# A state-space block with local attention on eight cores: a new order of all engines' calls, bias products in four groups, late loads in one place, another instruction for a floor

### What does this kernel compute?

```python
mod = (silu(c) @ wmod).reshape(B, 6, 1, -1)          # sa, ca, ga, sb, cb, gb; ga, gb kept away from zero
h = layernorm(x) * (1 + ca) + sa
x = x + ga * mamba(h)          # in-projection, 4-tap convolution, silu, 16 states, gate, out-projection
h = layernorm(x) * (1 + cb) + sb
x = x + gb * transformer(h)    # two layers

# mamba, for each of 16 states n:   state = exp(delta * A[n]) * state + delta * B[n] * u;   y += C[n] * state
# one layer of the transformer:
h = shift_token(x);  q, k, v = split(h @ wqkv)       # 8 heads of 64
q = l2norm(q) * q_scale;  k = l2norm(k) * k_scale;  q, k = rotary_xpos(q, k)
x = x + local_attention(q, k, v) @ wo                # windows of 64, each with the one before it
h = layernorm(shift_token(x)) * ln_g + ln_b
a, g = split(h @ w1 + b1)
x = x + (a * gelu(g)) @ w2 + b2
```

### What does the change do?

All the lists of calls get a new order. The loop of the second stage is turned: in VectorE's list the shift, the first rotations and the first square sums of a later item, and the residual of the next one, stand at the end of a slot instead of the beginning of the following one, with one maximum moved ahead of the last residual and the square sums moved behind the residual. `bias_rows` is called four times, for a layer and a half each, and counts on a semaphore of its own. The late loads are issued together behind the fourth row of C, no longer one or two behind each row from the seventh on. The floor under the sums of squares is made by a scalar_tensor_tensor with the sum itself as second operand.

```diff
@@ sync
-                        if pair * STATE + n >= 6:
-                            for dst, src in itertools.islice(late, 1 if pair == 0 and n < 12 else 2):
+                        if pair * STATE + n == ROWS - 1:
+                            for dst, src in late:
                                 sp.dma_start(dst, src).then_inc(s_late, 16)
@@ scalar
             head_rank(0, 1)
-            high_part(wqkv_whole, wqkv, 0)
             head_softplus(0, 0, range(HALVES))
...
             act.preload_act_table_set("silu_and_others")
+            high_part(wqkv_whole, wqkv, 0)
             head_silu(1, 1)
...
@@ vector, norm_sums
-                dve.tensor_scalar(ssm[t][:, :], ss[t][:, :], SUM_FLOOR, None, ALU.max).then_inc(ssm_done, 1)
+                dve.scalar_tensor_tensor(ssm[t][:, :], ss[t][:, :], SUM_FLOOR, ss[t][:, :],
+                                         ALU.max, ALU.max).then_inc(ssm_done, 1)
@@ vector, scans of the second pair
             scan(1, 3)
-            add_bias()
             scan(1, 4)
             scan(1, 5)
-            tail_gate(0)
+            add_bias()
             scan(1, 6)
             scan(1, 7)
+            tail_gate(0)
...
@@ vector, loop over slots
-                if b >= 0 and has(b + 3):
-                    shift_in(b + 3)
-                if b >= 0 and has(b + 2):
-                    rotate(b + 2, 0, 0)
-                    rotate(b + 2, 0, 1)
-                    norm_sums(b + 2, 0)
-                if b >= 0 and has(b):
-                    residual(b)
                 if b >= 0 and has(b + 1):
                     maxima(b + 1, 1, 0)
                     maxima(b + 1, 1, 1)
...
                 if has(b):
                     mid_rows(b, 0)
+                if has(b + 2):
+                    maxima(b + 2, 0, 0)
+                if has(b):
                     mid_rows(b, 1)
                 if has(b + 2):
-                    maxima(b + 2, 0, 0)
-                if has(b + 1):
-                    normalise(b + 1, 1, 0)
+                    maxima(b + 2, 0, 1)
                 if has(b):
                     mid_rows(b, 2)
                 if has(b + 1):
+                    normalise(b + 1, 1, 0)
                     normalise(b + 1, 1, 1)
                 if has(b):
                     residual_out(b)
-                if has(b + 2):
-                    maxima(b + 2, 0, 1)
+                if has(b + 4):
+                    shift_in(b + 4)
+                if has(b + 3):
+                    rotate(b + 3, 0, 0)
+                    rotate(b + 3, 0, 1)
+                if has(b + 1):
+                    residual(b + 1)
+                if has(b + 3):
+                    norm_sums(b + 3, 0)
@@ tensor
-            def bias_rows():
-
-
-                pe.wait_ge(s_late, ALL_LATE)
-                pe.wait_ge(pos_done[1], 2 * PAIRS)
-                for layer in range(DEPTH):
-                    for s in range(2):
...
+            def bias_rows(layer, s):
+
+                if layer == 0 and s == 0:
+                    pe.wait_ge(s_late, ALL_LATE)
+                    pe.wait_ge(pos_done[1], 2 * PAIRS)
+                    pe.wait_ge(duT_done, 3)
+                for j, (at, m) in enumerate(HID_BLOCKS):
+                    col = 2 * ((layer * 2 + s) * 3 + j)
+                    last = pe.matmul(pA[0:m, col:col + 2], w1_whole[layer][:, s * HID + at:s * HID + at + m],
+                                     ln_b[:, :], start=True, stop=True)
+                last.then_inc(b1_rows, 1)
...
             turn_du(1, 1)
+            bias_rows(0, 0)
+            bias_rows(0, 1)
+            spread_product(1, 0)
             reduce_state(0, 12)
-            spread_product(1, 0)
             spread_product(1, 1)
             reduce_state(0, 13)
             reduce_state(0, 14)
+            spread_product(1, 2)
+            bias_rows(1, 0)
             reduce_state(0, 15)
-            spread_product(1, 2)
             spread_product(1, 3)
-            bias_rows()
+            bias_rows(1, 1)
+            spread_product(1, 4)
             reduce_state(1, 0)
-            spread_product(1, 4)
             spread_product(1, 5)
...
```

More of the change, by code:

```diff
@@ L174, in block_kernel @@
         s_late = sem("s_late")
+        b1_rows = sem("b1_rows")
         s_cast = sem("s_cast")
@@ L644, in _ @@
             make_table(1, 0)
+            make_table(1, 1)
             head_delta(0, 0, 0)
@@ L665, in _ @@
             head_delta(1, 1, 0)
+            weigh(0, 11)
             head_delta(1, 1, 1)
-            weigh(0, 11)
+            spread_b(1, 0)
             weigh(0, 12)
-            spread_b(1, 0)
             weigh(0, 13)
@@ L720, in _ @@
                     newton(b + 1, 0)
+                if b >= 0 and has(b + 1):
+                    scale_key(b + 1, 0)
+                    add_rotated(b + 1, 1, 0)
+                if b >= 0 and has(b - 1):
+                    norm_rest(b - 1)
+                if b >= 0 and has(b + 1):
+                    add_rotated(b + 1, 1, 1)
+                    newton(b + 1, 1)
+                    scale_key(b + 1, 1)
         @block.scalar
@@ L1065, in _ @@
             decay(0, 9)
+            keep_b(1)
             decay(0, 10)
-            keep_b(1)
             decay(0, 11)
             head_rank(1, 1)
+            keep_x(1)
             decay(0, 12)
@@ L1103, in _ @@
             squares(0, 0, 0)
+            squares(0, 0, 1)
             shift_first(1)
-            squares(0, 0, 1)
             squares(0, 1, 0)
             squares(0, 1, 1)
+            keep_y(LAST)
+            keep_v(0, 0)
             norms(0, 0)
-            keep_y(LAST)
             keep_query(0, 0)
-            keep_v(0, 0)
+            squares(1, 0, 0)
             keep_v(0, 1)
[L1113 to L1116, removed]
             keep_key(0, 0)
             keep_query(0, 1)
+            squares(1, 0, 1)
+            norms(0, 1)
+            tail_square(LAST)
             tail_rstd(LAST)
+            exps(0, 0, 0)
             norms(1, 0)
             keep_key(0, 1)
-            exps(0, 0, 0)
+            squares(1, 1, 0)
             exps(0, 0, 1)
-            squares(1, 1, 0)
             squares(1, 1, 1)
@@ L1129, in _ @@
             keep_query(1, 0)
-            norms(1, 1)
             keep_v(1, 0)
             keep_v(1, 1)
+            norms(1, 1)
             for b in SLOTS:
-                if b >= 1 and has(b - 2):
-                    gelu_rows(b - 2, 2)
-                    act.preload_act_table_set("natural_log_exp_and_others")
[L1137 to L1175, removed]
-                if b >= 0 and has(b):
-                    keep_heads(b, 0)
-                if b >= 0 and has(b + 1):
-                    keep_query(b + 1, 1)
@@ new lines, in _ @@
+                if b >= 0 and has(b + 2):
+                    squares(b + 2, 0, 1)
+                if b >= 0 and has(b + 1):
+                    exps(b + 1, 0, 1)
+                    keep_key(b + 1, 1)
+                if b >= 0 and has_out(b - 1):
+                    keep_out(b - 1)
+                if b >= 0 and has(b + 2):
+                    squares(b + 2, 1, 0)
+                    norms(b + 2, 0)
+                if b >= 0 and has(b):
+                    norm_square(b)
+                if b >= 0 and has(b + 1):
+                    exps(b + 1, 1, 0)
@@ new lines, in _ @@
+                if b >= 0 and has(b):
+                    norm_rstd(b)
+                if b >= 0 and has(b + 2):
+                    squares(b + 2, 1, 1)
+                    keep_key(b + 2, 0)
+                if b >= 0 and has(b + 1):
+                    exps(b + 1, 1, 1)
+                if b >= 0 and has(b + 2):
+                    keep_query(b + 2, 0)
+                    keep_v(b + 2, 0)
+                    keep_v(b + 2, 1)
+                    norms(b + 2, 1)
+                if b >= 0 and has(b):
+                    act.preload_act_table_set("gelu_and_others")
@@ new lines, in _ @@
+                if has(b):
+                    gelu_rows(b, 0)
+                    gelu_rows(b, 1)
+                if has(b + 2):
+                    keep_query(b + 2, 1)
+                if has(b + 1):
+                    keep_heads(b + 1, 0)
+                if has(b):
+                    gelu_rows(b, 2)
+                    act.preload_act_table_set("natural_log_exp_and_others")
+                if has(b + 2):
+                    exps(b + 2, 0, 0)
+                if has(b + 3):
+                    squares(b + 3, 0, 0)
@@ L1181, in _ @@
+                if has(b + 1):
+                    keep_heads(b + 1, 1)
         @block.vector
@@ L1522, in _ @@
             scan(0, 2)
+            head_norm(1, 1)
             scan(0, 3)
-            head_norm(1, 1)
             scan(0, 4)
+            head_conv(1, 1, 0, 1)
+            head_conv(1, 1, 1, 1)
             scan(0, 5)
-            head_conv(1, 1, 0, 1)
             head_conv(1, 1, 0, 2)
-            head_conv(1, 1, 1, 1)
+            head_conv(1, 1, 1, 2)
             head_conv(1, 1, 0, 3)
```

(102 more changed lines are left out.)

75 lines of the change are left out of this document (34 added, 41 removed).

### What did one profiled run look like?

How to read it: one execution, slowest core, us unless ns; L and a number is a source line. 1 busy time by engine, 2 the same in 40 slices (tenths; PEclk the granted TensorE clock), 3 DMA queues, 4 the chain that set the end, 5 groups by cost and what they waited for, 6 DMA issues and landing times.

```text
span 338.9 us, 11035 instructions; the slowest of 8 cores (329.9 to 338.9 us)
## 1 busy us (share of the span) xinstructions
PE 306.3 (90%) x4449; PEld 247.3 (73%) x4449; DVE 272.9 (81%) x465; ACT 248.8 (73%) x497; POOL 196.1 (58%) x238
## 2 busy tenths in 40 slices
PE   8899979997799979698999999999999999997984
PEld 6677757586699777465677878877778778786863
DVE  0667995799968999979999799797997988975712
ACT  2699973894556717378688979979799798897743
POOL 4038995799696999863856365364462762630000
PEclk9999997999959979989999999999999999999999
DMA  6744383432322232000000000000000000000000
GB/s 138 178 171 125 42 190 69 110 92 70 95 78 81 80 82 66 0 1 3 2 1 2 3 3 2 0 2 3 1 2 2 1 2 4 17 3 16 2 15 16
DMA packets 15186, 15.00 MB, mean 44 GB/s; under 512 B 5393, under 2 KB 10111, under 8 KB 15135
## 3 DMA queue, kind: packets, MB, share of 16 engines
q1 hardware_dynamic: 14535, 14.03, 16.0%
q0 software_dynamic: 304, 0.13, 0.3%
q10 hardware_dynamic: 296, 0.13, 0.1%
HBM read 13.83 MB, written 0.59 MB: 43 GB/s over the span
## 4 chain that ended last, share of the span: by engine, by line
PE 49%; DVE 17%; issue 17%; ACT 14%; POOL 1%; DVEq 0%; POOLq 0%; ACTq 0%
PE dbu L1805 7%; PE bank L1870 6%; PE bank L1836 5%; DVE hst L1271 4%; PE dbu L1910 4%; PE dbu L2095 4%; PE bank L2011 3%; ACT pr L973 3%; DVE rot_b L1366 2%; PE bank L2077 2%; DVE rot_a L1361 2%; ACT vs L964 2%; DVE ss L1377 2%; ACT L1172 2%; PE bank L2038 1%
## 5 line engine op out<-in xcount | busy, mean ns | idle before, releaser
L560 POOL TENSOR_TENSOR hst<-hst,cs 128x1024 f32<-128x1024 f32 x30 | 74.7, 2513 | 10.1 <-DVE hst L1271 6.8
L1271 DVE TENSOR_TENSOR_SCAN hst<-dA,dbu 128x1024 f32<-128x1024 f32 x32 | 71.6, 2272 | 10.6 <-PE dbu L1805 6.5
L747 ACT ACTIVATE dA<-delta,a_neg 128x510 f32<-128x510 f32 x64 | 42.0, 711 | 13.9 <-DVE hst L1271 13.9
L605 POOL TENSOR_TENSOR rot_a<-rot_a,rot_b 128x512 f32<-128x512 f32 x32 | 40.6, 1281 | 16.8 <-DVE rot_b L1366 16.0
L973 ACT ACTIVATE pr<-dbu,nb,rn 128x128 f32<-128x128 f32 x128 | 48.2, 466 | 2.8 <-DVE nb L1393 1.7
L1870 PE MATMUL bank<-wqkv,hT 128*128 128x512 f32 x144 | 47.0, 437 | 2.5 <-DVE rot_b L1366 1.7
L1836 PE MATMUL bank<-ident,hst 128*128 128x128 f32 x256 | 35.9, 292 | 1.7 <-POOL hst L560 1.7
L1836 PEld LDWEIGHTS bank<-ident,hst 128*128 128x128 f32 x256 | 30.7, 150 | 6.2 <-POOL hst L560 3.0
L1870 PEld LDWEIGHTS bank<-wqkv,hT 128*128 128x128 f32 x144 | 24.8, 192 | 7.7 <-issue 3.0
L1870 PE MATMUL bank<-hf,w 128*128 128x256 f32 (+1 forms) x144 | 22.8, 293 | 4.8 <-DVE mid L1438 3.9
L1805 PE MATMUL dbu<-wmod,cv 64*64 64x64 f32 x1024 | 20.3, 238 | 5.7 <-DVE hst L1271 2.9
(11 more groups left out here) (196 smaller groups left out, 694.2 us busy)
## 6 DMA issues: line engine op xcount, KB each, us to landing
cs<-c_scratch SPq DMA_DIRECT2D x32, 256.0 KB, 3.5
wqkv_whole<-in_wqkv SPq DMA_DIRECT2D x2, 768.0 KB, 6.9
w_whole<-in_w SPq DMA_DIRECT2D x2, 341.0 KB
wo<-in_wo SPq DMA_DIRECT2D x1, 512.0 KB
out<-so SPq DMA_DIRECT2D x4, 128.0 KB, 1.8
xin<-in_x SPq DMA_DIRECT2D x2, 128.0 KB, 3.8
w_in<-in_W_in SPq DMA_DIRECT2D x1, 256.0 KB, 6.3
wmod<-in_wmod SPq DMA_DIRECT2D x1, 256.0 KB, 4.8
```

The lines of the kernel that those rows point to most:

```text
L560: pool.tensor_tensor(tile, tile, seqs(cs[g % ROWS][:, :]).unsqueeze(2).broadcast_to([128, 2, HALVES, SEQ]), ALU.mult).then_inc(hc_done, 1)
L605: pool.tensor_tensor(rot_a[t][:, c, :], rot_a[t][:, c, :], rot_b[t][:, c, :], ALU.add).then_inc(add_done, 1)
L747: last = act.activation(dA[r][:, :, k, 1:], seqs(delta[pair][:, k, :])[:, :, 1:], ACT.Exp, scale=a_neg[:, k, n:n + 1])
L1271: dve.tensor_tensor_scan(hst[n % RING][:, :, :, :].rearrange("p b k s -> p (b k s)"), dA[g % DECAYS][:, :, :, :].rearrange("p b k s -> p ( ...
```

### How long did it take before?

| what | value |
|---|---|
| time, median of 3 runs | 340.28 us (339.51 to 343.38) |
| the profiled execution's own time | 340.66 us |
| its span on the slowest core (core 3) | 338.9 us |
| spans of the eight cores | 329.9 to 338.9 us |
| TensorE matmul busy | 306.3 us, 90% |
| TensorE weight load busy | 247.3 us, 73% |
| VectorE busy | 272.9 us, 81% |
| ScalarE busy | 248.8 us, 73% |
| GpSimd busy | 196.1 us, 58% |
| chain of work that ended last | PE 49%, DVE 17%, issue 17%, ACT 14%, POOL 1% |

### What was expected?

TensorE's 20.8 us a step was taken to bound the transformer's gain. From 340.3 us, 7 us for seven steps and 3 us for the scans gave 330.3 us; forecast 330.5 us, range 324 to 337.5 us.

### Did it help?

The kernel now needs 1.0% less time.

| what | before | after |
|---|---|---|
| median of 20 runs | 339.89 us | 338.8 us |
| ratio after to before, 95% interval | | 0.9899 (0.9864 to 0.9934) |
| the profiled execution's own time | 340.66 us | 336.44 us |
| its span on the slowest core | 338.9 us | 334.6 us |

The ratio is taken over undisturbed runs alone, 9 of the changed kernel's 20, and so it is not the ratio of the two medians, which is 0.997. The kernel became 1.0% faster; 2.9% was forecast.

A forecast was written before the change was run, and what follows sets the result against it.

The forecast's parts named there:

- the sum: Whole kernel: 340.3 us less 7 us in the transformer's steps and 3 us in the scans, giving 330.3 us.
- The step that failed: Attention and feed-forward stage: two pieces leave VectorE's chain of waits, 1.0 us gained a step, seven steps, 7 us.
- ring of waits: Attention and feed-forward stage: waits from the down product through VectorE's list to TensorE's next normalisation hold the 22.06 us step.
- these 2.3 us: VectorE, transformer step: maximum with its product, about 0.83 us, moved ahead; square sums and floor, 1.47 us, moved behind the residual.
- the bound: Transformer step: TensorE would need about 20.8 us, limiting the gain to about 1.2 us a step.
- The scans' 3 us: Scan stage: bias products in four groups, addition two scans later, save 3 us of VectorE's 0.95 and 3.36 us waits.
- the front: Start of the kernel: its new order was counted as zero gain, as were the bunched loads.
- The strongest way to slower: Transformer steps: shift and rotations ahead of the residual wait for TensorE, losing about 1 us each; 344 us; slower 0.06.

### Why was the prediction wrong?

The prediction forecast 330.5 us, 2.9% faster, from 7 us in the transformer's steps and 3 us in the scans. The kernel became 1.0% faster, a ratio of 0.9899 (0.9864 to 0.9934).

**The main cause of the gain was not in the sum.** In the list of VectorE the change puts the first scan of the second pair ahead of VectorE's own product with the first pair's last row of C. GpSimd makes 30 such products, 2.5 us each, and is busy for 90 of the 100 us of the scans. Before, its next product needed that scan, which stood behind VectorE's product, and GpSimd was idle for 3.15 us on every core. With this one exchange made in the kernel of before, the time was 0.9888 of before (0.9803 to 0.9973, from few runs), the scans took 95.8 instead of 100.3 us on the mean of the cores, and GpSimd's idle time in them fell from 9.4 to 4.4 us. VectorE's product itself took 1.20 us there instead of 3.15, and what part of the gain is due to that is open. The whole change, with 94.3 us, has only 1.5 us more from everything else there. The prediction looked at VectorE's waits and not at GpSimd's, and so missed the exchange, which is one call moved in the full diff.

**The step that failed: 1.0 us gained in each of seven steps of the transformer.** The reading of the ring of waits was right: the items of the transformer follow each other at a fixed step, a maximum and the square sums stood in VectorE's list between the last residual of one item and the residual of the next, and the change took these 2.3 us out. What failed is the size. The prediction took TensorE's busy time in a 20 us window, scaled it to 20.8 us a step, and called that the bound. But TensorE's list, run without a single wait, takes 21.33 us: that was the step when one of ScalarE's copies was left out of the changed kernel, and its chain then held nothing but TensorE. (That is the list in the changed order; the old order was not run without waits.) So at most 0.7 us a step was to be had, not 1.2. And the new loop took 0.2 of them, 21.86 us a step after 22.06, because the ring closed over ScalarE instead: 10.8 us of TensorE, then 9.5 us of ScalarE from the normalisation's last product to the gelu, with 1.67 us in which VectorE waits. With the two pieces alone moved in the kernel of before, the step was 21.68 us and the five steps took 1.6 us less; with the change's whole loop they took 0.5 us less. The count was off as well: on core 3 before, five steps between last residuals take 21.9 to 22.1 us, but the last two take 16.43 and 13.20 us, and these two stayed as they were after the change (16.45 and 13.21 us).

The Trainium skill (Perfetto Trace Analysis, Identifying the Most-Contended Engine) warns that matmul busy time is no good measure of how close TensorE is to its limit, and advises the rate of useful arithmetic and the share of the weight loads. The first half agrees with this trace: the same work shows 20.9 us of busy time in a step of 22.06 us and needs 21.33. The share of the weight loads does not give the bound of this list: in the step of 21.33 us with no gap, they were busy 17.29 us, 81%, which read as headroom would promise room that wasn't there. Here the measurement decides.

**The scans' 3 us were gained, but not from the bias products to which they were put down.** The prediction counted 3 us of VectorE's waits of 0.95 and 3.36 us at these products as time won when they are made in four groups. The two waits did vanish, and the scans gained 6.0 us, twice what was counted. But of these waits only 1.5 us on the mean of the cores (0 to 2.73) came through to GpSimd, whose idle time went down by about as much as the scans did. The exchange alone, with the bias products still in one block, left at most 0.61 us of that. And the groups alone, in the kernel of before, gained nothing (1.0031, 0.9985 to 1.0077): TensorE then waited 4.11 us for the late loads, and GpSimd's wait of 3.15 us grew to 7.04. What the groups add in the whole change, with its earlier loads, is not shown; it is part of the 1.5 us that the change has beside the exchange.

**What the sum left out: the hand-over.** Between the last scan and the first item's last residual, the hand-over, the change lost 2.4 us (57.3 to 59.7 on the mean of the cores), and the first scan starts 1.2 us later. The prediction counted the front as zero and did not look at the hand-over, although the full diff moves a weight split of 1.74 us on VectorE into it. With the split put back among the scans, the hand-over shrank by 0.4 us only, and the scans grew by 3.0; with the orders of VectorE, ScalarE and TensorE put back around the split, it stayed at 59.8 us; with the old orders and no split in it, it was 57.2. VectorE's timelines show that the loss is complete before VectorE enters the loop: its last call ahead of it ends 32.8 us behind the last scan before, 35.2 after. Of these 2.4 us, 1.5 stand where VectorE has made the shift for the third item, 24.3 us behind the last scan instead of 22.8; with the split among the scans again it is 23.0, so 1.3 us are the split's. About 0.6 us more go with TensorE's clock, which fell just behind that on five of the eight cores: from the shift to the last call these five took 11.2 us and the other three 10.2 (10.05 before), and ahead of VectorE's third maximum the five waited 0.6 to 1.5 us for TensorE's score products and the three did not. Taking the split out does not give its 1.3 us back at the end, as VectorE then falls behind later: with the new orders and no split it is 2.0 us late at the last call. Which of the new lists brings the clock down, and the later start, for which no run was made, are left open.

On the mean of the cores the account closes: -6.0 in the scans, +1.2 at the start, +2.4 in the hand-over, -0.5 in the steps, +0.1 behind them, together 2.8 us, from 330.7 to 327.9 us at the end of VectorE's work.

**The strongest way to slower was not met.** It was that the rotations, now ahead of the residual, wait about 1 us a step for late products of TensorE. They waited 0.21 us, and for ScalarE.

### What carries over to other kernels?

When a piece is taken out of a ring of waits, the gain ends at the next ring, and the full engine's need is the time of its list without gaps, not its busy time in a stretch where it waits; measure it by taking work from another engine until the chain holds that engine alone. In a stage paced by one engine, go through the diff for what stands ahead of that engine's next input: one exchanged pair of calls was worth about as much as the whole new order. Look at the seams between stages too, since work moved out of a paced stage lands there.

### What did the runs show of the hardware?

The floor of the sums, 128x16 elements, took 595 ns on the mean as a tensor_scalar and 278 ns as a scalar_tensor_tensor with the same input twice (core 3); with the first form kept and only the two pieces moved out of the ring it stayed at 588 ns. The lines of VectorE's groups, before and after:

```profile
L1381 DVE TENSOR_SCALAR ssm<-ss 128x16 f32<-128x16 f32 x16 | 9.5, 595 | 0.6
```

```profile
L1380 DVE SCALAR_TENSOR_TENSOR ssm<-ss 128x16 f32<-128x16 f32 x16 | 4.4, 278 | 0.6
```

The difference is 5 us of VectorE's time in all on core 3. What it is worth in the kernel's time was not run. The means hide a wide spread: over all cores the first form took 0.17 to 1.00 us and the second 0.17 to 1.31 us, so the form alone does not make it short.

VectorE's product of 128x1024 elements with the last row of C took 3.15 us before and 1.20 us with the scan ahead of it. On core 0 the long one began at 82.10 us, while a product of GpSimd's ran, and ended 1.1 us behind that one's end at 84.16 us.

TensorE's granted clock was 0.83 in the ten us that begin 20 us behind the last scan on five of the eight cores after the change, and on none before; that is a third of the stretch at the lower level, 1.2 GHz. On core 2 TensorE had waited 0.85 us for GpSimd and 1.65 us for ScalarE shortly before, and then one group of score products took 1.81 us instead of 1.04 us. The Trainium skill (TensorE: Matmul & The Clock Gate, Part 1) says that the clock follows how busy TensorE has been of late, and the trace agrees in this place. The lower clock is not needed for a long hand-over: with ScalarE's order put back, two cores kept the full clock through it and took 60.1 and 60.6 us. But in the changed kernel the two cores that kept it throughout took 58.6 and 57.8 us, and the other six 60.2 on the mean.

In the scans the clock went the other way. Its mean there over the eight cores was 0.952 before, 0.976 with the exchange alone and 0.996 after the change. Whether the higher clock shortened the scans or is a mark of fewer waits, no run parts.
